# Keys, targets and features of an edge group: ordered by SyncE in two parts instead of by ScalarE

**Trace summary.** The page is one execution under the profiler, slowest core; times in us unless marked ns, Lnnn a source line. Parts: engine busy times, 40 slices in busy tenths (PEclk is TensorE's granted clock), DMA queues, the critical chain, the costliest instruction groups (busy, mean ns, idle before and its releaser), DMA issues.

```text
span 3700.5 us, 60329 instructions
## 1 busy us (share of the span) xinstructions
PE 3071.2 (83%) x17102; PEld 2260.2 (61%) x17102; DVE 2706.3 (73%) x6822; ACT 1827.6 (49%) x4722; POOL 2474.3 (67%) x1568
## 2 busy tenths in 40 slices
PE   4878888888888888888888888886788888899996
PEld 3777888788787887778877787873222222322222
DVE  5677777777777777777777777766877775787786
ACT  3454555455555555455555455555355553343433
POOL 1267666666667666766667666763588888487884
PEclk7989999999999999999999999997899998899998
DMA  8633333433333333333333333323545442233220
GB/s 299 257 59 53 51 58 59 55 50 57 59 59 51 54 58 59 56 49 59 58 59 52 52 58 59 57 19 73 159 134 153 139 146 85 71 88 86 74 73 9
DMA packets 272221, 296.55 MB, mean 80 GB/s; under 512 B 142606, under 2 KB 222071, under 8 KB 272141
## 3 DMA queue, kind: packets, MB, share of 16 engines
q1 hardware_dynamic: 91165, 163.98, 14.7%
q0 software_dynamic: 125440, 13.32, 11.7%
q10 hardware_dynamic: 55536, 118.21, 11.6%
HBM read 214.04 MB, written 81.32 MB: 80 GB/s over the span
## 4 chain that ended last, share of the span: by engine, by line
POOL 29%; DMA 27%; PE 18%; issue 13%; DVE 6%; SPq 3%; ACT 3%; POOLq 1%; DVEq 0%
DMA edge_counts<-small 26%; POOL edge_counts L513 21%; PE PS L1491 6%; PE PS L1514 5%; PE PS L1523 3%; POOL nodes_and_gaps L504 3%; SPq L393 2%; POOL scores L568 2%; POOL late_scores L568 2%; POOL counts_and_logs L551 1%; DVE PS L1240 1%; DVE counts_and_logs L1215 1%; PE PS L1503 1%; DMA edge_counts<-counts_and_logs 1%; DVE late_scores L1229 1%
## 5 line engine op out<-in xcount | busy, mean ns | idle before, releaser
L1391 PE MATMUL PS<-spread_pieces,source_onehots 128*128 128x320 f32 x7840 | 1393.1, 337 | 355.9 <-ACT spread_pieces L665 219.2
L513 POOL DMA_INDIRECT edge_counts<-small x752 | 1204.5, 1602 | 645.7 <-DMA edge_counts<-small 394.1
L1391 PEld LDWEIGHTS PS<-spread_pieces,source_onehots 128*128 128x128 f32 x7840 | 1311.1, 210 | 387.5 <-ACT spread_pieces L665 374.3
L665 ACT ACTIVATE spread_pieces<-scores,h_features 128x128 fp32r<-128x128 f32 x3920 | 1179.2, 389 | 180.5 <-DVE scores L1012 107.3
L1379 PE MATMUL PS<-row_table,target_onehots 125*128 125x320 f32 x3920 | 658.5, 315 | 41.2 <-DVE nodes_and_gaps L970 20.3
L1379 PEld LDWEIGHTS PS<-row_table,target_onehots 125*128 125x128 f32 x3920 | 596.9, 191 | 124.0 <-DVE nodes_and_gaps L970 88.9
L650 ACT ACTIVATE scores<-nodes_and_gaps 128x512 fp32r<-128x512 f32 x98 | 61.7, 630 | 979.9 <-DVE nodes_and_gaps L1000 979.9
L504 POOL DMA_INDIRECT nodes_and_gaps<-xj_rows,small x392 | 398.1, 1016 | 206.8 <-issue 89.6
L568 POOL TENSOR_TENSOR late_scores<-late_scores,max_of_targets 125x896 f32<-125x896 f32 x199 | 418.3, 2141 | 103.2 <-ACT max_of_targets L741 79.3
L970 DVE SCALAR_TENSOR_TENSOR nodes_and_gaps<-PS,small,nodes_and_gaps 128x64 f32<-128x64 f32 x1568 | 440.6, 281 | 21.9
L976 DVE TENSOR_SCALAR source_onehots<-scores,h_features 128x632 fp32r<-128x632 f16 x784 | 444.7, 568 | 3.2
(11 more groups left out here) (196 smaller groups left out, 2672.5 us busy)
## 6 DMA issues: line engine op xcount, KB each, us to landing
counts_and_logs<-edge_counts SPq DMA_DIRECT2D x70, 980.0 KB
edge_counts<-counts_and_logs SPq DMA_DIRECT2D x50, 766.0 KB, 13.8
edge_counts<-counts_and_logs SPq DMA_DIRECT2D x35, 980.0 KB
counts_and_logs<-tile_keys ACTq DMA_DIRECT2D x48, 512.0 KB, 9.5
nodes_and_gaps<-tile_keys ACTq DMA_DIRECT2D x48, 512.0 KB
running_max<-fetch_targets ACTq DMA_DIRECT2D x48, 312.5 KB
max_of_targets<-fetch_targets ACTq DMA_DIRECT2D x48, 312.5 KB
v_nodes<-fetch_targets ACTq DMA_DIRECT2D x48, 312.5 KB
```

Source lines behind the costliest of these rows:

```text
L513: pool.indirect_dma_start(cnt_dram, bass.IndirectOffsetOnAxis(ap=index[:, s:s + 1], axis=0), value[:, s:s + 1], None, compute_op=ALU.add). ...
L665: nc.scalar.activation(spread_pieces[:, s, :, h, :], pieces[:, :, s * F:(s + 1) * F], ACT.Copy, scale=hi_is[u][:, h, s:s + 1]).then_inc(se ...
L1391: ins = nc.tensor.matmul(PS[:, b, 0:HI * F], onehot[:, s, b * P:b * P + 128], spread_pieces[:, s, i].rearrange("p h f -> p (h f)"), start= ...
```

**Old kernel.**

- median of 3 runs: 3696.04 us (3695.62 to 3697.3)
- the profiled execution: 3702.28 us
- its span (first to last instruction): 3700.5 us
- busy: PE, VectorE, GpSimd, ScalarE: 83%, 73%, 67%, 49% of the span
- edge stage: first message of a group to the last one's: 82.9 to 2464.3 us
- DMA moved: 296.55 MB, 80 GB/s over the span

**Reference program.**

```
x_j = ssp(ssp(x) @ W_j.T + b_j);  g = edge_attr @ W_att.T
m   = x_i + segment_sum(x_j[dst] * g, src)       # then three residual blocks
x   = layernorm(x + gate * x + ssp(m) @ W_v.T + b_v)
h   = transformer_conv(transformer_conv(x))      # softmax over the edges of each target
out = layernorm(x + h)
```

**Change tried.** SyncE gets a function `feed(q, u)`, called for q = 4 to 96 in written-out code between the weights' loads and the wait for all scatters. It orders targets and features of group q+1 when the first round of scatters of group q-4 may begin, and the keys of group q+1 when its second round may begin. These are the moments at which `count_added` lets GpSimd's own rounds go; the waits for the buffers to be free (`target_matched`, `fT_copied`, `matched`) stay. ScalarE keeps only the loads of the first groups, up to group 4; in its loop, and in the groups behind it, it orders none.

```
+            def feed(q, u):
+
+                if LOCKED and q > BEHIND:
+                    sp.wait_ge(sem("count_added"), 16 * G * (q - BEHIND))
+                sp.wait_ge(sem("target_matched"), NF * q)
+                load_targets(sp, q + 1, 1 - u)
+                sp.wait_ge(sem("fT_copied"), q)
+                load_features(sp, q + 1, 1 - u)
+                if LOCKED:
+                    sp.wait_ge(sem("count_added"), 16 * G * (q - BEHIND) + 16 * ROUND)
+                sp.wait_ge(sem("matched"), G * q)
+                load_keys(sp, q + 1, 1 - u)
+
+            sp.wait_ge(sem("counts_cleared"), 16 * FILLS)
+            for q in range(BEHIND, NG - 1):
+                feed(q, q % 2)
             sp.wait_ge(sem("count_added"), 16 * EJ)
...
-            def edge_group(g, u, late=False, last=False, edges=True):
+            def edge_group(g, u, last=False, edges=False, features=False):
...
-                        if not late:
+                        if features:
                             load_features(act, g + 3, 1 - u)
...
-            for u in range(2):
-                edge_group(u, u)
-            with act.Fori(1, NG // 2 - 2) as k:
+            for g in range(BEHIND):
+                edge_group(g, g % 2, edges=g < BEHIND - 1, features=g < BEHIND - 2)
+            with act.Fori(BEHIND // 2, NG // 2 - 1) as k:
                 for u in range(2):
                     edge_group(2 * k + u, u)
-            for u in range(4):
-                edge_group(NG - 4 + u, u % 2, late=u > 0, last=u == 3, edges=u < 2)
+            for u in range(2):
+                edge_group(NG - 2 + u, u, last=u == 1)
```

More of the change, by code:

```diff
@@ L64 @@
 EDGES_AT = 1
+LOCKED = True
 NF = len(FETCHED)
```

**Effect.** Run time went down by 9.3%.

The changed kernel takes 3353.49 us (median of 4 runs, 3350.33 to 3366.42) against 3696.67 us, a ratio of 0.907 with a 95% interval of 0.9058 to 0.9082. The forecast was 3336 us, with a range of 3310 to 3450. The profiled execution took 3350.33 us (span 3348.5), 352 us less than that of before.

What follows compares the result with a forecast made beforehand. GpSimd's wait for its own scatters, delayed by loads, was taken as the bound. 92 groups falling from 24.51 to 20.6 us (10.35 + 10.25) save 360 us: 3342 us profiled, 3336 us median, range 3310 to 3450.

Steps and rivals of the forecast that it cites:

- The bound and its cause: Edge stage: loads in flight under a round's last scatter cost GpSimd 4.28 us of waiting, making that round 14.14 us.
- The one early round of the earlier trace rows: First scatter group: loads moved in the round's first two thirds and it lasted 10.35 us, taken for the new first round.
- The second round: GpSimd's second scatter round of a group, keys ordered at its start: 10.25 us, bounds 10.16 and 12.0 us.
- Against the median: Whole kernel: 360 us less gives 3342 us for the profiled execution, 3336 us for the median, 6.2 us apart as before.
- The length of the first load: Targets and features, ordered as the first round begins, move for 7 us and so hide under the round.
- Its two rivals in bytes and engines: First load's length: 5.7 us by bytes, or nearer 10 us if 125 rows use 5 engines, group then 22.5 us.
- this rival's mark: Targets outlast the round's first half: load ends over about 9 us after round start; group 22.5 us, 3512 us; chance 0.12.
- VectorE and PE: Edge stage: they need 20.1 us a group, half a microsecond below GpSimd; rival, they take over: 21.2 us, 3392 us, chance 0.15.
- The gathers: A group's last two gathers meet target loads, landing up to 6 us later; shifts VectorE's period once, without adding up.
- Nothing gained: Rival: SyncE orders 4 us or more late, so loads still fall under the fourth scatter: 3696 us; chance 0.05.
- A time above that of the kernel before: Slower rival: gathers held up by targets make VectorE late by 11 us, the stall returns, keys add 2 us: 3880 us; chance 0.03.

Runs made afterwards that it cites:

- e1: Changed kernel, but SyncE orders the loads at ScalarE's old moments, features behind the keys: 3739.04 us, ratio 1.0108 to the kernel before.
- e2: Changed kernel without the two waits on count_added, so SyncE orders as soon as buffers are free: 3698.87 us, ratio 0.9999 to the kernel before.
- e5: Changed kernel, with SyncE making one 64-byte DRAM round trip before ordering targets and features: 3363.35 us, ratio 0.9097 to the kernel before.
- e6: Changed kernel, with SyncE making two 64-byte DRAM round trips before ordering targets and features: 3567.25 us, ratio 0.9649 to the kernel before.
- e7: Changed kernel with 128 rows instead of 125 in a target load: 3329.73 us, ratio 0.9014 to the kernel before.
- e8: Changed kernel with 16 rows instead of 125 in SyncE's target loads, so messages are other numbers: 3349.22 us, ratio 0.9059 to the kernel before.
- e4: Kernel before the change, ScalarE still ordering, with 128 rows instead of 125 in a target load: 3437.40 us, ratio 0.9294.

**Why the prediction was right, and which terms were off.**

*The bound and its cause.* GpSimd's wait for its fourth scatter, made by loads in flight, was the right reading: e1, e2, e5 and e6 move the loads and little else, and the stall comes, goes or changes rounds with them. The one early round of the earlier trace rows told the outcome: 10.35 us forecast for the first round, 10.36 in the mean over the groups. What the runs do not show is where in its way the scatter is held up by the loads.

*The second round* was mis-sized: 10.25 us forecast, 10.39 in the mean. The group takes 20.75 us, not 20.6, 0.15 x 92 = 14 us less gain than forecast. The excess is in GpSimd's own issue. These are the rows of the gathers on the page after and on that of e7; before they took 1016 ns on average:

```profile
L522 POOL DMA_INDIRECT nodes_and_gaps<-xj_rows,small x392 | 420.0, 1071 | 206.6 <-issue 69.8
```

```profile
L522 POOL DMA_INDIRECT nodes_and_gaps<-xj_rows,small x392 | 399.9, 1020 | 197.5 <-issue 68.9
```

Four gathers a group at 0.055 us more are 0.22 us. It is not that GpSimd never pauses: it never does in e7 either, where the gathers take 1.02 us and the group 20.61. Nor is it simply the bytes of the target loads: in e8, nearly without them, the gathers take 1.04 us and the group 20.67. What lengthens them is open.

*Against the median.* 14 us were lost in the stage and 6.5 us gained around it (5.7 behind, 0.8 ahead), so the profiled execution took 3350 us where 3342 was forecast; that these 6.5 us came was luck. The other 9 of the 17 us between 3336 and 3353 are the step from the profiled execution to the median: I took 6.2 us off, as before, but this profiled execution was the fastest of its four, 3.2 us below their median.

*The length of the first load*, 7 us: it is 7 us. Its two rivals in bytes and engines are told apart by e4 and e7. The Trainium skill's rule on the engines of a transfer ("DMA: Bandwidth & Descriptors", section "Why a DMA increments its semaphore by 16 and not by 1") agrees with the trace: with 128 rows for 125 the load falls from 7 us to 3. A row of the trace before agrees too: at the end of the loads, while GpSimd waits, the DMA share is 0.31, or five sixteenths, at 125 GB/s (the engines are not shown singly).

```profile
1035.00:1036.00 1.00, 1.00 (x9) 1.00 (x8) 0.96 (x4) 1.00 (x5) 0.00 (x0) 1.00 0.31 125
```

What I drew from that rule was wrong: that without the keys the load would stay near 10 us and the group at 22.5. By the rule the keys, on all 16 engines, put 32 KB on each of the five that carry 125 KB of targets and 4 KB of features. Without them 129 of 161 KB are left, so 8 of the 10 us (an estimate), and that is under the 9 us that I set as this rival's mark. e6 shows how near that rival was: an order 4.6 us later (in the mean) gives a group of 23.0 us.

*VectorE and PE.* They need less than I took: 20.75 - 1.66 = 19.1 us a group for VectorE, against 20.1. Its wait for PE fell from 2.2 to 0.4 us, with PE's clock at 0.99. PE is busy for 1773.7 / 92 = 19.3 us of a group. So this rival had about 1.5 us of margin, not half a microsecond. The mark that I set for it, under 1.5 us of wait for gathers, was passed by a little, 1.66.

*The gathers* let VectorE begin 4.3 us later against GpSimd, and it adds nothing, as forecast ("up to 6 us").

*The other rivals.* "Nothing gained" did not happen, but e2 is that case built: the order on SyncE without the moment gives 0.9999. The sentence of the Trainium skill on issuing engines that share the same DMA engines ("DMA: Bandwidth & Descriptors", section "Issuing engines are not separate DMA queues") agrees with it. A time above that of the kernel before came only in e1, and by another way than the rival's: a moment 1.2 us later than ScalarE's.

**What to carry to other kernels.**

When an engine waits for its own transfers in rounds, look at what else is in flight when the last of a round is written, and order the other transfers by the semaphore that starts the round, not by the moment at which their buffers come free. One round in the old trace where the transfers happened to lie elsewhere gave the new round's time here. A transfer of 125 rows that is in the way is worth trying with 128 before anything is moved: three rows more, and 261 us less here.

**What the runs showed of the hardware that was not expected.**

- Two loads of 125 rows with 2560 bytes from one DRAM row take more than twice as long as two of 128: with the features, 7 us at 103 GB/s against 3 us at 205 GB/s (e7). Ahead of the stage, where such loads are in flight together with the clearing of the table, the first scatter, which waits for that, came at 165.88 us with 125 rows and at 150.92 with 128 (166.48 and 152.07 without the change).
- A round trip of 64 bytes in DRAM, ordered and awaited by SyncE, took 1.8 us (from 1165.83 to 1167.63 us in e5, next order included), and two took 4.4 us (from 1270.38 to 1274.78 in e6), less than the 2.5 to 3 us each put from a scatter.
- GpSimd's gathers take 1.07 us to issue in the changed kernel, 1.04 in e8, and 1.02 in e7 and in the kernel before. In the first three it never pauses, so that is not the cause, which was not found.
